# Storing the split Q and K rows once, repeating them in the loads, and moving the issue of both to SyncE

**Profiler page.** How to read it: one execution, slowest core, us unless ns; L and a number is a source line. 1 busy time by engine, 2 the same in 40 slices (tenths; PEclk the granted TensorE clock), 3 DMA queues, 4 the chain that set the end, 5 groups by cost and what they waited for, 6 DMA issues and landing times.

```text
span 575.5 us, 10625 instructions
## 1 busy us (share of the span) xinstructions
PE 468.1 (81%) x3312; PEld 332.9 (58%) x3344; DVE 388.0 (67%) x980; ACT 354.8 (62%) x617; POOL 265.4 (46%) x229
## 2 busy tenths in 40 slices
PE   0780699796979998687999969697998778999996
PEld 0450466564557676455667645464655466878785
DVE  2569889979757866565786657577787756273552
ACT  2273687666668678666867866584878538254360
POOL 1005478675538588634848774366473031010110
PEclk9996799798989999998999989797999889999999
DMA  5909896637887674887666587866683200010011
GB/s 188 303 6 259 288 291 229 191 129 268 259 252 239 222 223 152 292 244 237 230 220 204 179 275 231 249 219 216 181 295 130 74 0 2 0 38 10 26 38 36
DMA packets 71881, 102.48 MB, mean 178 GB/s; under 512 B 5152, under 2 KB 38432, under 8 KB 71840
## 3 DMA queue, kind: packets, MB, share of 16 engines
q1 hardware_dynamic: 59648, 90.17, 48.7%
q10 hardware_dynamic: 12192, 11.80, 6.6%
HBM read 87.27 MB, written 14.68 MB: 177 GB/s over the span
## 4 chain that ended last, share of the span: by engine, by line
PE 55%; DVE 13%; ACT 11%; issue 10%; ACTq 5%; DMA 4%; SPq 1%; DVEq 0%
PE bank_t L792 14%; PE bank_c L803 10%; PE bank_s L777 6%; ACTq L356 4%; ACT probs L606 4%; PE bank_c L930 4%; PE bank_m L930 4%; PE bank_m L743 3%; ACT scores L597 3%; PE bank_m L833 3%; DVE scores L1092 3%; DMA stack_k<-term_rows 3%; PE bank_t L910 2%; PE bank_s L910 2%; DVE probs L1102 2%
## 5 line engine op out<-in xcount | busy, mean ns | idle before, releaser
L479 POOL TENSOR_TENSOR ring<-ring,mask_add 128x1024 f32<-128x1024 f32 x96 | 205.7, 2142 | 0.0
L597 ACT ACTIVATE scores<-scores,row_low 128x512 f32<-128x512 f32 x256 | 176.4, 718 | 39.8 <-DVE row_low L1092 24.4
L792 PE MATMUL bank_t<-cst,scores 128*128 128x128 f32 x1024 | 163.7, 284 | 35.4 <-ACT probs L606 18.8
L1092 DVE CUSTOM_DVE_ANT_0 scores<-bank_s,ring 128x512 f32<-128x512 f32 x256 | 166.6, 683 | 15.3 <-PE bank_s L782 13.9
L792 PEld LDWEIGHTS bank_t<-cst,scores 128*128 128x128 f32 x1024 | 125.7, 146 | 85.2 <-ACT scores L597 22.3
L606 ACT ACTIVATE probs<-bank_t 128x512 f32<-128x512 f32 x160 | 94.3, 589 | 53.8 <-PE bank_t L792 53.0
L777 PE MATMUL bank_s<-stack_k,stack_q 96*128 96x512 bf16 x256 | 101.4, 400 | 30.7 <-issue 16.2
L1102 DVE COPY probs<-bank_t 128x512 f32<-128x512 f32 x96 | 66.2, 690 | 85.9 <-PE bank_t L792 84.8
L476 POOL TENSOR_TENSOR pool_spare<-eps 128x1 f32<-128x1 f32 x96 | 21.4, 223 | 148.9 <-DMA ring<-in_fside_Bx16xSxS 114.8
L803 PE MATMUL bank_c<-probs,V 128*32 128x256 f32 x1024 | 70.1, 420 | 2.3 <-DVE ctx_tok L1117 2.3
L777 PEld LDWEIGHTS bank_s<-stack_k,stack_q 96*128 96x128 bf16 x256 | 25.5, 100 | 50.9 <-DVE row_low L1092 25.8
(11 more groups left out here) (118 smaller groups left out, 545.9 us busy)
## 6 DMA issues: line engine op xcount, KB each, us to landing
ring<-in_fside_Bx16xSxS SPq DMA_DIRECT2D x128, 512.0 KB, 4.9
stack_q<-term_rows SPq DMA_DIRECT2D x13, 384.0 KB, 4.1
stack_k<-term_rows SPq DMA_DIRECT2D x13, 384.0 KB, 5.3
term_rows<-parts ACTq DMA_DIRECT2D x12, 384.0 KB, 5.0
term_rows<-parts ACTq DMA_DIRECT2D x12, 256.0 KB, 4.7
probs<-in_x SPq DMA_DIRECT2D x4, 512.0 KB, 9.7
w_raw<-in_L_cond_W SPq DMA_DIRECT2D x2, 1024.0 KB, 5.8
out<-o_sb SPq DMA_DIRECT2D x8, 256.0 KB, 2.2
```

What stands on the lines that cost most here:

```text
L479: pool.tensor_tensor(src, src, mask_add[:, bass.ds(b * NT + q, 2), :], ALU.add).then_inc(masked, 1)
L597: act.activation(scores[:, u % NSC, :], scores[:, u % NSC, :], ACT.Exp, scale=-1.0, bias=row_low[:, u % NSC:u % NSC + 1]).then_inc(exped, 1)
L792: mm = pe.transpose(bank_t[u % 2][:, P * k:P * k + P], scores[:, u % NSC, P * k:P * k + P], ident)
L1092: dve.tensor_tensor_reduce(out=scores[:, u % NSC, :], in0=bank_s[u % NSB][:, :], in1=ring[:, c % RING, u % 4 // 2, u % 2, :], scale=-1.0, ...
```

**Old kernel.**

| what | value |
|---|---|
| median of 3 runs | 576.81 us |
| the profiled execution | 577.26 us, its span 575.5 us |
| busy over the span | PE 81%, PEld 58%, DVE 67%, ACT 62%, POOL 46% |
| chain of waits, by engine | PE 55%, DVE 13%, ACT 11%, issue 10%, ACTq 5%, DMA 4% |
| chain of waits, line 356 on ScalarE's sequencer (ACTq) | 4% |
| DMA | 102.48 MB in 71881 packets, mean 178 GB/s |

**Task.**

```python
x = rotate_groups_of_four(x, theta, phi)
emb = silu(sin_emb(timestep)) @ W_ada + b_ada
scale, shift = split(emb)
x = ln(x) * (1 + scale) + shift
q, k, v = heads(x @ Wq + bq), heads(x @ Wk + bk), heads(x @ Wv + bv)
scores = einsum("bhqd,bhkd->bhqk", q / sqrt(16), k) + attention_bias     # bias: 4 x 16 x 512 x 512
probs = softmax(where(src_mask, -inf, scores))
x = x + (merge(einsum("bhqk,bhkd->bhqd", probs, v)) @ Wo + bo)
h = ln(x) * g2 + beta2
out = x + gelu2(h @ W1 + b1) @ W2 + b2
```

**Modification.** The parts are stored once each, in an order in which the row of a partition holds four heads side by side. A stack is filled by seven loads, one for each run of equal parts in the list of terms, some of which repeat a part over several rows. For that order the columns of Wq and Wk are reordered within each 64 by ScalarE, and their biases by the load. All stores and stack loads are issued by SyncE, at c = 16, 18 and after 19 of its loop over bias loads, which is no longer a loop over batches. GpSimd adds the output bias row to X ahead of time, where VectorE added it after the residual.

```diff
-TERMS = [(0, 1), (0, 0), (0, 2), (1, 0), (1, 1), (2, 0)]
+TERMS = [(0, 2), (0, 1), (0, 0), (2, 0), (1, 0), (1, 1)]
...
+RUNS = []
 for side in range(2):
...
+    runs = []
+    for at, term in enumerate(TERMS):
+        if runs and runs[-1][0] == term[side]:
+            runs[-1][2] = at + 1
+        else:
+            runs.append([term[side], at, at + 1])
+    RUNS.append(runs)
+MOVES = len(RUNS[0]) + len(RUNS[1])
...
-STORE_AT, STACK_AT = [47, 62], 53
+STORE_AT, STACK_AT = 16, 18
+ROW_AT = 14
...
-        term_rows = nc.dram_tensor("term_rows", (4, P, len(TERMS), S), BF16, kind="Internal").ap()
+        part_rows = nc.dram_tensor("part_rows", (4, 3, P, S), BF16, kind="Internal").ap()
...
         def stack(eng, b, g, first=False):
             through = [] if first else [(qk_done, b * UNITS + 16 * (g - 1))]
-            in_dram = [(stored, 16 * len(STORES) if first else b * (32 * len(STORES)) + (16 if g == 0 else 32) * len(STORES))]
+            in_dram = [(stored[g // 2], 32 if first else b * 32 + 32)]
             await_all(eng, *through, *in_dram)
             r = 64 * (g % 2)
-            for dst, m in ((stack_q, g // 2), (stack_k, 2 + g // 2)):
-                eng.dma_start(dst[:, g % 2, :, :], term_rows[m, r:r + 64].rearrange("(h d) s n -> (d s) h n", h=4))\
-                    .then_inc(stacked[g % 2], 16)
+            for dst, m, runs in ((stack_q, g // 2, RUNS[0]), (stack_k, 2 + g // 2, RUNS[1])):
+                for part, lo, hi in runs:
+                    src = part_rows[m, part, r:r + 64, :].rearrange("(o d h) s -> o d (h s)", o=1, h=4)
+                    eng.dma_start(dst[DH * lo:DH * hi, g % 2, :, :].rearrange("p h s -> p (h s)"),
+                                  src.broadcast_to([hi - lo, DH, 4 * S])).then_inc(stacked[g % 2], 16)
...
-            for side, part, lo, hi, step in STORES:
-                m = 2 * side + i
-                n = (hi - lo) // step + 1
-                eng.dma_start(term_rows[m, :, lo:hi + 1:step, :],
-                              parts[:, part, m:m + 1, :].broadcast_to([P, n, S])).then_inc(stored, 16)
+            for m in (i, 2 + i):
+                eng.dma_start(part_rows[m].rearrange("a p s -> p a s"), parts[:, :, m, :]).then_inc(stored[i], 16)
...
             def batch(b, last):
                 for c in range(RING, LOADS + RING):
...
+                    if not last and c == STORE_AT:
+                        store_parts(sp, b + 1, 0)
+                        store_parts(sp, b + 1, 1)
+                    if not last and c == STACK_AT:
+                        stack(sp, b + 1, 0)
                 if not last:
                     stack(sp, b + 1, 1)
-            with sp.Fori(0, B - 1) as b:
-                batch(b, False)
-            batch(B - 1, True)
+            for b in range(B):
+                batch(b, b == B - 1)
...
+            def add_bo(b):
+                pool.wait_ge(x_turned, (b + 1) * NT)
+                pool.wait_ge(normed, (b + 1) * NT)
+                dst = X[:, bass.ds(b * NT, NT), :]
+                pool.tensor_tensor(dst, dst, bo_row[:, :].rearrange("p (o d) -> p o d", o=1).broadcast_to([P, NT, D]), ALU.add)\
+                    .then_inc(wo_bias, 1)
...
+                    if not last and c == ROW_AT:
+                        add_bo(b + 1)
...
+            pool.wait_ge(rows_in, 16 * 6)
+            add_bo(0)
             with pool.Fori(0, B - 1) as b:
...
-            act.activation(w_qk[:, :, 0:D], w_qk[:, :, 0:D], ACT.Copy, scale=DH ** -0.5).then_inc(wscaled, 1)
+            for at, scale in ((0, DH ** -0.5), (D, 1.0)):
+                for c in range(NC):
+                    dst, src = (w[:, c, at:at + D].rearrange("p (r n) -> p r n", n=64) for w in (w_qk, w_qk_raw))
+                    act.activation(dst.rearrange("p r (d h) -> p r d h", h=4), src.rearrange("p r (h d) -> p r d h", h=4), ACT.Copy,
+                                   scale=scale).then_inc(wscaled, 1)
...
-                    if not last and u in STORE_AT:
-                        store_parts(act, b + 1, STORE_AT.index(u))
-                    if not last and u == STACK_AT:
-                        stack(act, b + 1, 0)
...
                 dve.wait_ge(wo_done, b * 2 + i + 1 + FREE_1)
-                dve.tensor_tensor(dst, src, dst, ALU.add).then_inc(wo_bias, 1)
-                dve.wait_ge(wo_bias, b * 2 + i + 1)
-                dve.tensor_tensor(dst, dst, bo_row[:, :].rearrange("p (o d) -> p o d", o=1).broadcast_to([P, 2, D]), ALU.add)\
-                    .then_inc(y_done, 1)
+                dve.wait_ge(wo_bias, b + 1)
+                dve.tensor_tensor(dst, src, dst, ALU.add).then_inc(y_done, 1)
```

More of the change, by code:

```diff
@@ L46 @@
 PI_IN = 3.1415925
-TERMS = [(0, 1), (0, 0), (0, 2), (1, 0), (1, 1), (2, 0)]
+TERMS = [(0, 2), (0, 1), (0, 0), (2, 0), (1, 0), (1, 1)]
 ROWS = len(TERMS) * DH
 PAIRS = [(0, 0), (0, 1), (1, 0)]
-MOVES = 2
-STORES = []
+RUNS = []
 for side in range(2):
[L58 to L62, removed]
+    runs = []
[6 more added lines that the diff above has]
+MOVES = len(RUNS[0]) + len(RUNS[1])
 SIN_E, COS_E, COS_T, SIN_T, COS_P, SIN_P, ANGLES = 0, 4, 8, 12, 16, 20, 24
@@ L197, in rotate_then_attend_then_feed_forward @@
         mask_raw = mask_words.bitcast(U8).rearrange("p (t k) -> p t k", t=TILES)
+        w_qk_raw = flat[:, TILES * D + TILES * S // 4:][:, 0:NC * 2 * D].rearrange("p (c n) -> p c n", c=NC)
         emb_wide = ctx_tok[:, :, :].rearrange("p t d -> p (t d)").rearrange("p (c n) -> p c n", c=2 * B)
@@ L210, in rotate_then_attend_then_feed_forward @@
         bias_in = [[sem(f"bias_in{i}_{h}") for h in range(2)] for i in range(RING)]
-        stored = sem("stored")
+        stored = [sem(f"stored{i}") for i in range(2)]
         stacked = [sem(f"stacked{i}") for i in range(2)]
@@ L331, in stack @@
             through = [] if first else [(qk_done, b * UNITS + 16 * (g - 1))]
-            in_dram = [(stored, 16 * len(STORES) if first else b * (32 * len(STORES)) + (16 if g == 0 else 32) * len(STORES))]
+            in_dram = [(stored[g // 2], 32 if first else b * 32 + 32)]
             await_all(eng, *through, *in_dram)
             r = 64 * (g % 2)
-            for dst, m in ((stack_q, g // 2), (stack_k, 2 + g // 2)):
-                eng.dma_start(dst[:, g % 2, :, :], term_rows[m, r:r + 64].rearrange("(h d) s n -> (d s) h n", h=4))\
-                    .then_inc(stacked[g % 2], 16)
-        def stored_before(b):
-            return b * (32 * len(STORES))
+            for dst, m, runs in ((stack_q, g // 2, RUNS[0]), (stack_k, 2 + g // 2, RUNS[1])):
[3 more added lines that the diff above has]
+                                  src.broadcast_to([hi - lo, DH, 4 * S])).then_inc(stacked[g % 2], 16)
         def store_parts(eng, b, i):
@@ L387, in _ @@
             for w, at in ((wq, 0), (wk, D)):
-                sp.dma_start(w_qk[:, :, at:at + D], w.rearrange("(c p) n -> p c n", p=P)).then_inc(proj_in, 16)
+                sp.dma_start(w_qk_raw[:, :, at:at + D], w.rearrange("(c p) n -> p c n", p=P)).then_inc(proj_in, 16)
             for v, at in ((bq, 0), (bk, 2)):
-                sp.dma_start(b_qk[:, at:at + 2], v).then_inc(proj_in, 16)
+                for r in range(2):
+                    sp.dma_start(b_qk[64 * r:64 * r + 64, at:at + 2],
+                                 v[64 * r:64 * r + 64, :].rearrange("(h d) m -> d h m", h=4)).then_inc(proj_in, 16)
             sp.dma_start(w_v[:, :, :], wv.rearrange("(c p) n -> p c n", p=P)).then_inc(proj_in, 16)
@@ L403, in load_bias @@
                 q0 = HALF * (blk % 2)
-                src = bias[b] if first else bias[bass.ds(b, 1)].rearrange("o h q k -> (o h) q k")
+                src = bias[b]
                 for i in range(2):
@@ L427, in _ @@
             sp.dma_start(beta2_col[:, :], beta2).then_inc(rows_in, 16)
-            sp.wait_ge(stored, stored_before(1))
             def batch(b, last):
@@ L439, in batch @@
                         stack(sp, b, 3)
+                    if not last and c == STORE_AT:
[3 more added lines that the diff above has]
+                        stack(sp, b + 1, 0)
                 if not last:
                     stack(sp, b + 1, 1)
-            with sp.Fori(0, B - 1) as b:
-                batch(b, False)
-            batch(B - 1, True)
-            sp.wait_ge(stored, stored_before(B))
+            for b in range(B):
+                batch(b, b == B - 1)
+            for i in range(2):
+                sp.wait_ge(stored[i], 32 * B)
             sp.dma_start(w1_raw[:, :, :], w1.rearrange("(c p) f -> p c f", p=P)).then_inc(w1_in, 16)
@@ L551, in _ @@
             deviations(0, NT)
-            act.wait_ge(proj_in, 16 * 6)
-            act.activation(w_qk[:, :, 0:D], w_qk[:, :, 0:D], ACT.Copy, scale=DH ** -0.5).then_inc(wscaled, 1)
+            act.wait_ge(proj_in, 16 * 8)
+            for at, scale in ((0, DH ** -0.5), (D, 1.0)):
[3 more added lines that the diff above has]
+                                   scale=scale).then_inc(wscaled, 1)
```

(11 more changed lines are left out.)

**Estimate beforehand.** TensorE, 81% busy, was taken to set the pace in the attention part. Gains of 28 + 2 + 3 + 2 + 2 us less losses of 24 + 2 us gave 11 us net: 566 us, between 553 and 580.

**Effect.** Run time went up by 8.8%.

The changed kernel takes 628.5 us (median of four runs, 627.38 to 629.65) against 577.9 us before: the ratio is 1.088, with a 95% interval of 1.081 to 1.096. It is 50 us slower; 566 us had been forecast. Some executions of a kernel ran over 1.5% longer than its fastest, at a lower granted clock; the ratios leave these out, the medians do not.

A forecast was written before the change was run, and what follows sets the result against it.

The forecast's parts named there:

- The step that failed: Load of the next batch's first stack: landing at least 5.3 us, so 7 us of waiting at each of three boundaries.
- A second term: Late bias loads: the sum of gains and losses gave them no cost.
- The slower case: Stores and seven-part loads hold up stack and bias ring some 14 us per boundary: 588 us or more, chance 0.10.
- the start: Kernel start: GpSimd waits for six small loads before masking further bias tiles; 2 us lost, reordering of weights included.
- the lower clock behind it: After the wait for the first stack at each of three boundaries: 1 us lost each to a lower TensorE clock.
- The gain from freeing ScalarE: End of the first three batches: six blocks of store issues, about 4.7 us each, leave ScalarE; 28 us gained.
- the addition that left the chain: Before the feed-forward part: adding the output bias row, 2.73 us, leaves the chain; a smaller gain.

**Why the prediction was wrong.**

**The main cause of the 50 us** is the way the new stack loads are spread over the DMA engines. The repeating loads name the copies as their outermost dimension, 3 x 16 x 2048 or 2 x 16 x 2048, and such a load ran on as many engines as there are copies: in the slow stretches a share of 0.19 of 16 engines was busy with three copies (3.0 engines), and 0.13 (2.1 engines) when the loads were cut to two copies. The Trainium skill states this in "DMA: Bandwidth & Descriptors", section "Why a DMA increments its semaphore by 16 and not by 1": the number of engines is the largest up to 16 that divides the slowest dimension, not of size one, of both sides. The traces agree, three for 3 and 48, two for 2 and 32. With the repetition written out as loads of 16 rows each, the same bytes on the same queue, the kernel took 570.35 us instead of 628.5, a ratio to before of 0.992 instead of 1.088. By the traces, the span grew by 50.6 us over the kernel before: 15.9 us up to the first product with V, then 14.2, 12.5 and 13.2 us over the first three batches, less 5.2 us from there to the end.

**The step that failed** is the prediction's price for the load of a first stack: "a landing of at least the 5.3 us seen for this load on SyncE's queue", which gave 7 us of waiting at each boundary. The 5.3 us belonged to a load of 96 partitions that all engines shared (a share of 1.07 from 50 to 51 us of the kernel before, when only rows of stacks were in flight); the new loads were taken to be as quick because the bytes were the same and the rows longer. TensorE waited 42.2 us at the three boundaries, 14.1 each, 21 us more than priced. With the loads spread and nothing else changed it waited 7.2 us at each.

**A second term stood at nothing.** The sum had no cost for late bias loads, and as far as the traces show that was the larger miss. Of the 55.4 us by which the trace of the changed kernel is longer than that with spread loads, 21 us lie in the stretches with the three boundaries, 6 us before the first product with V, and some 28 us elsewhere in the batches. A stretch here is eight units, from one product with V to the next: in the second batch two are 2.6 and 5.7 us longer, in the third 5.4 and 5.6 us, while the others but that of the boundary agree within 0.2 us. A bias load ran on all 16 engines (a share of 1.04 from 254 to 256 us, while nearly all packets in flight were rows of bias tiles), so it lands only when the crowded two or three have worked off their share of it, too; rows of bias tiles were among the three packets in flight after the first boundary. The median landing of a bias load went from 4.9 to 9.7 us, and to 4.3 us once the stacks were spread. One of these delays was followed in the trace, that of 5.7 us in the second batch: GpSimd waits for a bias tile, gets late to its part in splitting Q and K, and ScalarE waits for that before its next exponential:

```profile
256.37 0.19 POOL L478 TENSOR_TENSOR pool_spare<-eps 128x1 f32<-128x1 f32 x1 [8.12 <-DMA ring<-in_fside_Bx16xSxS]
...
265.38 0.63 ACT L597 ACTIVATE parts<-qk_rest 128x512 bf16<-128x512 f32 x1 [5.34 <-POOL qk_rest L362]
```

ScalarE waited so six times, 26.5 us in all; before the change, and with spread loads, this wait does not occur. For the other stretches the cause is argued from these sums, not followed. The chain of waits of the kernel after shows two late bias loads in the last batch, which has no boundary of its own at its end:

```profile
445.04 13.63 DMA ring<-in_fside_Bx16xSxS
...
466.29 10.98 DMA ring<-in_fside_Bx16xSxS
```

There one stretch of eight units took 16.4 us instead of 9.3 with spread loads.

**The slower case was named, but priced as unlikely.** It was that loads and stores would hold up the bias ring and the stack by some 14 us at each boundary, at a chance of 0.10. The 14 us came about, by a mechanism that the prediction did not have. Its time, 588 us or more, was still 40 us short of the measured one, because the sum had 2 us for the start and nothing for the stretches away from the boundaries.

**What of the sum held.** With spread loads TensorE waited 7.2 us at a boundary, as estimated, because SyncE issues the first stack just before TensorE wants it; with stores and stack issued four units earlier this fell to 1.5 us (4.6 / 3), and the second and third batches, 98.2 and 96.8 us with spread loads and the later bias row, became 91.6 and 89.9 us. Of these 6.6 and 6.9 us the wait is 5.4 (20.9 less 4.6, over three), so 7 us for it and 1 us for the lower clock behind it were about right for loads that all engines share. The gain from freeing ScalarE was put at 28 us, two blocks of 4.7 us a batch. It was not tried by itself; but with spread loads, the later bias row and the earlier issue those two batches are 9.3 and 12.9 us shorter than before (100.9 and 102.8 us), of which two blocks of 4.7 us would be 9.4. That fits the second batch; what shortened the third by 3.5 us more was not separated.

**The start was under-priced.** Two us were put down for GpSimd waiting for small rows and for the weights. GpSimd waited 28.9 us there, VectorE 14.2 us for its masks, and TensorE 15.0 us in one piece for VectorE; the first product with V came 15.9 us later than before, 9.9 us later with spread loads, and 1.0 us later when the addition also stood behind the masks. Moving the addition behind the masks was worth 6.5 us with spread loads (570.35 to 563.81 us) and some 7 us in the changed kernel (628.5 to 621.13). On the other hand, from the last batch's first product with V to the end the kernel after took 188.1 us instead of 193.3: the addition that left the chain, 2.73 us before, is one part of that; the rest was not separated.

**What to carry to other kernels.**

Before pricing a load by the landing time of an older one, look at its outermost dimension: here a leading repeat of two or three made it a transfer on two or three engines, with rows of 4 KB, and the bias loads queued behind it, which use all engines, came late. A profile shows it as a stretch in which everything waits for DMA while the DMA share is a small whole number of sixteenths. When issues are taken off a busy engine, find the place of the last issue that still hides the whole landing: here four units earlier made some 20 us (563.81 to 543.06 us, measured on two chips, beside 576.4 and 582.34 us for the kernel before). Some 16 us of it are the shorter wait for stacks (20.9 to 4.6 us).

**What the runs showed of the hardware that was not expected.**

- Crowding a few DMA engines delayed loads that have nothing to do with the crowded ones: 512 KB bias loads on the same queue took 9.7 us in the median instead of 4.3 us.
- More and smaller transfers were the faster way here: a stack by twelve loads of 64 KB, landing in 2.3 us in the median, beat one by seven of up to 192 KB by 58 us. An issue took 0.42 us in the median on SyncE. What the five further issues cost by themselves was not measured.
- After the long waits TensorE's granted clock stood at 0.50 (1.2 GHz), from 178 to 194 us at the first boundary; TensorE had been idle for 15.27 us up to 188.82.
